# Routed experts behind attention on one core: results scattered back by token, eight late tiles moved ahead of the experts, weights split during attention

**Profile.** One profiled execution on the slowest core, in us unless ns is written; L12 is line 12 of the kernel. 1 busy time (PEld: TensorE's weight loads), 2 busy tenths in 40 slices (PEclk: granted clock), 3 DMA queues, 4 the chain that ended last, 5 costly groups with the idle time before them and its releaser, 6 DMA issues. The chain is left out here.

```text
span 1786.8 us, 34539 instructions
## 1 busy us (share of the span) xinstructions
PE 1645.2 (92%) x10888; PEld 1492.6 (84%) x10889; DVE 1046.3 (59%) x2242; ACT 826.2 (46%) x1628; POOL 497.9 (28%) x504
## 2 busy tenths in 40 slices
PE   8899999999999959897609999999999999988997
PEld 7899999999999848797508888888888888877886
DVE  6777777777778757576533333333333333338987
ACT  5566666565655545455203333333333333335553
POOL 4423223222000030654751020111022400007775
PEclk9999999999999969999859999999999999999999
DMA  3211111111011060211252121122122111114544
GB/s 113 95 43 42 42 42 45 40 47 37 25 37 36 25 230 7 89 73 60 104 192 99 53 88 56 53 91 88 54 90 90 53 53 56 53 43 122 159 144 139
DMA packets 102463, 134.34 MB, mean 75 GB/s; under 512 B 11620, under 2 KB 89572, under 8 KB 102252
## 3 DMA queue, kind: packets, MB, share of 16 engines
q1 hardware_dynamic: 85948, 86.56, 14.8%
q0 software_dynamic: 15312, 44.58, 7.5%
q10 hardware_dynamic: 1120, 2.10, 0.3%
HBM read 79.71 MB, written 53.49 MB: 75 GB/s over the span
## 5 line engine op out<-in xcount | busy, mean ns | idle before, releaser
L794 DVE TENSOR_TENSOR e_aT_lo<-e_bank,e_aT_hi 128x512 fp32r<-128x512 f32 x136 | 94.1, 692 | 239.2 <-ACT e_aT_hi L781 239.2
L757 PE MATMUL e_bank<-e_w_hi,e_xT_hi 128*128 x544 | 225.9, 415 | 0.0
L757 PE MATMUL e_bank<-e_w_hi,e_xT_lo 128*128 x544 | 214.0, 393 | 0.0
L757 PE MATMUL e_bank<-e_w_lo,e_xT_hi 128*128 x544 | 213.3, 392 | 0.0
L800 DVE TENSOR_TENSOR e_prod<-e_silu_g,e_bank 128x512 f32<-128x512 f32 x136 | 93.6, 688 | 189.9 <-PE e_bank L757 189.9
L1394 ACT ACTIVATE e_y<-e_bank 128x256 f32<-128x256 f32 x136 | 52.2, 384 | 320.8 <-PE e_bank L33 320.8
L1565 POOL DMA_INDIRECT y<-y_rows,place_i x128 | 131.7, 1029 | 218.1 <-POOLq L1253 179.4
L608 DVE TENSOR_REDUCE bmax<-s_pair 128x1 f32<-128x512 f32 (+1 forms) x192 | 166.1, 866 | 12.1 <-PE s_pair L33 9.1
L346 ACT ACTIVATE pT_hi<-t_pair 128x512 fp32r<-128x512 f32 (+1 forms) x192 | 136.0, 749 | 78.6 <-PE t_pair L470 76.8
L627 DVE TENSOR_TENSOR pT_lo<-t_pair,pT_hi 128x512 fp32r<-128x512 f32 (+1 forms) x192 | 160.1, 862 | 17.5 <-ACT pT_hi L346 15.5
L339 ACT ACTIVATE prob<-s_pair,negmax 128x1024 f32<-128x1024 f32 x128 | 141.7, 1116 | 57.1 <-DVE negmax L620 51.2
(11 more groups left out here) (294 smaller groups left out, 4562.9 us busy)
## 6 DMA issues: line engine op xcount, KB each, us to landing
e_h<-x_rows SPq DMA_DIRECT2D x136, 128.0 KB, 2.0
y_rows<-e_y SPq DMA_DIRECT2D x136, 128.0 KB, 1.7
XS<-in_x SPq DMA_DIRECT2D x32, 256.0 KB, 2.7
XR<-in_x SPq DMA_DIRECT2D x32, 256.0 KB, 2.6
x<-XR SPq DMA_DIRECT2D x32, 256.0 KB, 2.1
out<-Z SPq DMA_DIRECT2D x16, 512.0 KB
Z<-x SPq DMA_DIRECT2D x2, 2048.0 KB, 15.6
e_w_raw<-in_gate_w POOLq DMA_DIRECT2D x7, 512.0 KB, 4.2
```

The costliest lines, as they stand in the source:

```text
L757: mm = pe.matmul(out[:, 0:I], l, w, start=(c == 0 and k == 0), stop=(c == HC - 1 and k == 2))
L794: dve.tensor_tensor(flat(aT_lo, par), a_bank[:, 0:I], flat(aT_hi, par).bitcast(F32), ALU.subtract).then_inc(f.aT_lo_done, 1)
```

**Old kernel.**

| what | value |
|---|---|
| time, median of 3 runs | 1790.76 us (1788.8 to 1791.09) |
| the profiled execution's own time | 1788.52 us |
| its span in the trace | 1786.8 us |
| granted TensorE clock, mean | 0.965 |
| busy: PE, DVE, ACT, POOL | 92%, 59%, 46%, 28% |

**Computes.**

```python
x = L0_attn_x                                       # (4, 2048, 256) float32
h = _layernorm(x) * (1 + ca) + sa                   # sa, ca, ga, ... from silu(c) @ wmod, per batch
x = x + ga * attention(h)                           # one head of 128, softmax over 2048 keys
h = _layernorm(x) * (1 + cb) + sb
shared = (silu(h @ shared_gate.T) * (h @ shared_up.T)) @ shared_down.T
probs = sigmoid(h @ router_w.T + routing_bias)      # 8 experts
scores, indices = top_k(probs, 2)
scores = scores / sum(scores, axis=-1)
combined = sum over the two experts e of a token: score * (silu(h @ gate_w[e]) * (h @ up_w[e])) @ down_w[e]
x = x + gb * (shared + combined)
```

**Modification.**

- The shared and all experts' weights are split during the attention, one matrix (a piece) per group of queries: SyncE loads it, GpSimd splits it into two parts, and SyncE stores both parts in DRAM. The experts load ready parts, in 12 transfers per expert.
- Some buffers of the attention share memory with the later phases' tiles, so that the shared weights and the attention's result of two batches are loaded while the attention still runs. The statistics of the second layer norm are joined during the attention.
- The shared phase has 40 steps instead of 32: steps 32 to 39 do the shared gated block of one more tile each. The plan of the experts' blocks is made on VectorE in steps 34 to 36. The groups that are routed and sent together have 4 steps (before, 8, 8, 8, 4 and 4), and the rows are sent from where they were computed, without a copy.
- Each row carries four more columns (its token, its place, two scores). The experts weigh their own result and scatter it to the token's row by an indirect DMA from GpSimd, which now also loads the blocks. A scatter waits for the one before it.
- The last phase does 24 tiles. It reads the first result by plain transfers of 4 tiles, and the second is added to it in memory by an accumulating transfer from GpSimd's queue. Its norm's scale and shift are applied after the transposition, on ScalarE.

```diff
 # attention_phase
+            def load_piece(i):
+                if i:
+                    sp.wait_ge(piece_out, 32 * i)
+                sp.dma_start(piece_raw[:], d.matrices[i]).then_inc(piece_in, 16)
+            def store_piece(i):
+                sp.wait_ge(piece_split, 2 * i + 2)
+                o = W * (i % 3)
+                for part, src in enumerate((piece_hi[:].bitcast(F32), piece_raw[:])):
+                    sp.dma_start(d.w_parts[i // 3, :, part, o:o + W], src).then_inc(piece_out, 16)
...
             for G in range(ALL):
...
+                if 0 <= G - 2 < PIECES:
+                    store_piece(G - 2)
+                if 0 <= G - 1 < PIECES:
+                    load_piece(G - 1)
...
+                if G == NG * (NB - 1) + 3:
+                    sp.wait_ge(o_mm, NG * (NB - 1))
+                    for g in range(NG * (NB - 1) - 3, NG * (NB - 1)):
+                        sp.wait_ge(x1_out[g % 3], 16 * (g // 3 + 1))
+                    for b in d.first_half:
+                        d.load_rows(sp, b)
+                if G - 2 == PIECES:
...
+                    sp.dma_start(d.w_shared[:].bitcast(F32), d.w_parts[0].rearrange("p a n -> p (a n)")
+                                 ).then_inc(d.shared_ready, 16)
...
+            def split_piece(i):
+                pool.wait_ge(piece_in, 16 * i + 16)
+                pool.tensor_copy(piece_hi[:], piece_raw[:]).then_inc(piece_split, 1)
+                pool.wait_ge(piece_split, 2 * i + 1)
+                pool.tensor_tensor(piece_raw[:].bitcast(F32R), piece_raw[:], piece_hi[:].bitcast(F32),
+                                   ALU.subtract).then_inc(piece_split, 1)
...
 # shared_phase, TensorE (ALL is d.steps + d.extra = 40)
+            pe.wait_ge(router_split, 2)
+            pe.wait_ge(d.shared_ready, 16)
+            for n in range(ALL):
+                if n >= 2:
+                    f.pe_down(pe, n - 2, n % 2, weights)
+                if n >= 1:
+                    f.pe_turn_products(pe, n - 1, (n - 1) % 2)
+                if n + 1 < ALL:
+                    f.pe_turn_rows(pe, n + 1, (n + 1) % 2, turned_columns(n + 1))
+                if 1 <= n < STEPS:
+                    pe.wait_ge(logit_done, n)
+                f.pe_gate_up(pe, n, n % 2, weights, router(n) if n < STEPS else iter(()))
+                if n % GS == 0 and 0 < n <= STEPS:
+                    ranks(n // GS - 1)
...
 # shared_phase, VectorE
+                if n % GS == 0 and 0 < n <= STEPS:
+                    place(n // GS - 1)
+                if n % GS == GS - 1 and n < STEPS:
+                    choose(n // GS)
+                if n == STEPS:
+                    dve.tensor_copy(free_i[:], base[0:1, GROUPS, :]).then_inc(free_known, 1)
+                if n == STEPS + 2:
+                    plan_ends()
+                if n == STEPS + 3:
+                    plan_experts()
+                if n == STEPS + 4:
+                    plan_rows()
...
 # experts_phase, SyncE and GpSimd
+            for e in range(1, E):
+                if e >= 2:
+                    end = sp.value_load(d.ends_i[0:1, e - 2:e - 1], min_val=1, max_val=NBLK)
+                    hold(sp, d, f.y_mm, end)
+                for k in range(PIECES):
+                    part, o = k % 2, PIECE * (k // 2)
+                    sp.dma_start(d.w_all[:, e % 2, 3 * W * part + o:3 * W * part + o + PIECE].bitcast(F32),
+                                 d.w_parts[e + 1, :, part, o:o + PIECE]).then_inc(d.w_ready, 16)
+                    sp.wait_ge(d.w_ready, 16 * (PIECES * (e - 1) + k + 2))
...
+            def scatter(m, par):
+                if inside(m - 1, NBLK):
+                    hold(pool, d, y_sent[1 - par], 16 * half(m - 1, 1 - par) + 16)
+                hold(pool, d, f.y_out, m + 1)
+                pool.indirect_dma_start(d.y_rows, bass.IndirectOffsetOnAxis(ap=goes_to[:, par, :], axis=0),
+                                        y[:, par, :], None).then_inc(y_sent[par], 16)
             def load(m, par):
+                row = pool.value_load(d.table[0:1, 0, at(m)], min_val=0, max_val=d.all_rows - P)
+                pool.dma_start(h[:, par, :], d.x_rows[ds(row, P), :]).then_inc(h_in[par], 16)
             def step(n, par):
                 if inside(n + 2, NBLK):
+                    pool.wait_ge(ride_done, n + 1)
+                    hold(pool, d, f.xT_mm, n + 1)
                     load(n + 2, par)
                 if inside(n - 2, NBLK):
+                    scatter(n - 2, par)
...
 # last_phase (LATE is 24, C is 4 tiles, RING is 8)
+            for k, q in enumerate(order):
+                pool.wait_ge(y_in[k % RING], 16 * (turn(k) + 1))
+                pool.dma_start(slot(k), y_v[1, :, C * q:C * q + C, :], accum_op=ALU.add).then_inc(y_sum[k % RING], 16)
...
+            def load(k):
+                q = order[k]
+                sp.dma_start(slot(k), y_v[0, :, C * q:C * q + C, :]).then_inc(y_in[k % RING], 16)
```

More of the change, by code:

```diff
@@ L116, in attention_phase @@
         xr_in = [sem(f"xr_in{i}") for i in range(3)]
-        x1_out = [sem(f"x1_out{i}") for i in range(3)]
+        x1_out = d.x1_out
         silu_c, w_split = sem("silu_c"), sem("w_split")
@@ L282, in _ @@
                         output_weights(b)
+                if m >= NG + 2:
+                    split_piece(m - NG - 2)
+                for b in range(NB - 2):
+                    if m == NG * (b + 2) + 4:
+                        deviations(pool, d, b)
+            for i in range(ALL - NG - 2, PIECES):
+                split_piece(i)
+            deviations(pool, d, NB - 2)
         @block.scalar
@@ L663, in _ @@
                     residual_statistics(G - 2)
+                for b in range(NB - 1):
+                    if G == NG * (b + 1) + 2:
+                        dve.wait_ge(d.stats1_done, 2 * NG * (b + 1))
+                        join_statistics(dve, d, b)
                 if has_m(m):
@@ L737, in pe_turn_rows @@
             pe.wait_ge(f.xT_lo_done, m)
-        for c in range(streams * HC):
-            mm = pe.transpose(x_bank[:, P * c:P * c + P], rows[:, P * c:P * c + P], d.ident[:])
+        for c in range(f.columns_at(m)):
+            mm = pe.transpose(x_bank[:, P * c:P * c + P], rows(c), d.ident[:])
         mm.then_inc(f.xT_mm, 1)
@@ L805, in gated_blocks, with join_statistics, deviations, columns_of @@
     return f
[L808 to L821, removed]
+def join_statistics(dve, d, b):
+    tb = slice(d.TB * b, d.TB * b + d.TB)
+    mean = lambda k: d.stats1[:, tb, 3 * k + 1]
+    second = lambda k: d.stats1[:, tb, 3 * k + 2]
+    gap, both, squares = d.mean_gap[:, tb], d.mean_sum[:, tb], d.squares[:, tb]
+    dve.tensor_tensor(gap, mean(0), mean(1), ALU.subtract).then_inc(d.moments, 1)
+    dve.tensor_tensor(both, mean(0), mean(1), ALU.add).then_inc(d.moments, 1)
+    dve.tensor_tensor(squares, second(0), second(1), ALU.add).then_inc(d.moments, 1)
+    dve.wait_ge(d.moments, 5 * b + 3)
+    dve.scalar_tensor_tensor(out=gap, in0=gap, scalar=(d.row - 4) / 4.0, in1=gap,
+                             op0=ALU.mult, op1=ALU.mult).then_inc(d.moments, 1)
+    dve.wait_ge(d.moments, 5 * b + 4)
+    dve.tensor_tensor(squares, squares, gap, ALU.add).then_inc(d.moments, 1)
+def deviations(pool, d, b):
+    tb = slice(d.TB * b, d.TB * b + d.TB)
+    pool.wait_ge(d.moments, 5 * b + 5)
+    pool.tensor_scalar(d.mean_gap[:, tb], d.squares[:, tb], 1.0 / (d.row - 4), EPS, ALU.mult, ALU.add
+                       ).then_inc(d.rstd_done, 1)
+    pool.wait_ge(d.rstd_done, 2 * b + 1)
+    pool.tensor_tensor(d.rstd[:, tb], d.mean_gap[:, tb], d.minus_half[:], ALU.pow).then_inc(d.rstd_done, 1)
+def columns_of(parts, lo_at, o, n):
+    return lambda c: parts[:, o + n * c:o + n * c + n], lambda c: parts[:, lo_at + o + n * c:lo_at + o + n * c + n]
+def shared_phase(nc, d, x1, router_w, router_bias):
     N, H = x1.shape
-    I = shared_gate.shape[2]
+    I = d.I
     HC, IC = H // P, I // P
@@ L832, in shared_phase @@
     STEPS = d.steps
-    CHUNK = TB // 2
+    ALL = STEPS + d.extra
+    GROUPS = len(d.groups)
+    GS = STEPS // GROUPS
+    RING = d.ring
+    NBLK = d.blocks
+    W = d.piece
+    ROW = d.row
     Z, rows = d.Z, d.mod_rows
@@ L869, in shared_phase @@
[L869 to L877, removed]
+        best1, code1, best2, code2, total, gap, place2 = (
+            sb(n, [P, GS, 2], F32) for n in ("best1", "code1", "best2", "code2", "total", "gap", "place2"))
@@ L882, in shared_phase @@
         route, rank_mm, placed = sem("route"), sem("rank_mm"), sem("placed")
-        sent = [sem(f"sent{g}") for g in range(len(d.groups) - 1)]
-        z_v = x1.rearrange("(b t p) h -> b p t h", p=P, t=TB)
+        sent = [sem(f"sent{i}") for i in range(RING)]
+        free_known, padded, plan = sem("free_known"), sem("padded"), sem("plan")
         block = ctx.enter_context(nc.Block())
-        CHOSEN = 13
-        SCORED = CHOSEN + 4
+        CHOSEN = 12
+        SCORED = CHOSEN + 6
         ROUTE = SCORED + 6
-        FEW = 4
```

(159 more changed lines are left out.)

892 lines of the change are left out of this document (393 added, 499 removed).

**Forecast.** TensorE was taken to bound the kernel nearly everywhere. The terms, 42 + 14 + 39 + 8 + 5 - 39 - 7 - 8, sum to 54 us saved and a time of about 1736 us, with a range of 1705 to 1768.

**Outcome.** New time over old: 0.9641, so faster.

The changed kernel takes 1727.12 us (median of 4 runs, 1720.55 to 1728.08), against 1789.84 us before (4 runs, 1788.8 to 1791.09). The ratio is 0.9641, with a 95% interval of 0.9616 to 0.9667. The profiled execution took 1720.55 us, 6.6 us less than the median, and its span is 1719.0 us.

What follows compares the result with a forecast made beforehand.

Steps and rivals of the forecast that it cites:

- The seam before the experts: Before the experts, TensorE's 50.8 us wait for the first rows falls to about 9 as eight tiles cover it: 42 saved.
- The start of the shared phase: There TensorE's waits of 16.5 and 5.1 us fall to about 8 through early loads and joined statistics: 14 us saved.
- The eight tiles: Moved from last to shared phase at 4.92 us each: 39 us saved, 39 lost, and 7 lost to the plan on VectorE.
- The routing: In the shared phase, routing in eight groups instead of five adds stalls: 8 us lost.
- The start of the last phase: At the last phase's start, resident weights save perhaps 8 us.
- The 5 us for a low clock behind the gaps: Stretches where the clock was low behind the gaps before the experts and shared phase: 5 us saved.
- The strongest rival: In the experts, GpSimd's scatter chain stretches blocks to 5.2 us: 73 us lost, about 1810 us; chance of slower 0.10.
- The pace in the prediction: In the experts, 634/136 = 4.66 us per block, the base from which a stretch to 5.2 us was reckoned.
- the attention and the experts: Both stages should stay at their pace, the attention because the splits run where GpSimd is mostly idle; no us given.

**Why the prediction was right, and which of its terms were not.**

The prediction was 1736 us, with a range of 1705 to 1768; 1727.12 us were measured, against 1789.84 before. The main cause was named rightly: TensorE stood still before the experts, and this seam, between the last product of the shared phase and the first gate product of the experts, fell from 53.4 to 8.3 us. That is 45.1 of the 67.8 us by which the profiled execution became shorter. Two things close the seam together: the last group's 16 sends begin before TensorE is through with the shared phase, instead of 19.1 us behind it, and the eight late tiles run meanwhile. With the late tiles taken out the seam is 32.3 us and the kernel takes 1745.78 us. With the tiles kept and the rows routed and sent in four groups of eight steps, in two row buffers, the seam is 9.9 us, but the kernel takes 1746.87, because the routed steps wait for the buffers. With no late tiles and groups of eight the seam is 50.1 us and the kernel takes 1783.78, 0.3% below the kernel before.

- **The seam before the experts** was predicted to shrink by 42 us, because the late tiles cover the sends and the plan, and it shrank by 45.1. Right, but the prediction gave the whole of it to the cover. Without the late tiles the seam is already down by 21.1 us (53.4 to 32.3), and the cover takes the remaining 24.0. The 21.1 us are the earlier start of the last group's sends: in the kernel before, the sends of the group ahead ended at 892.2, the experts' program began at 903.3, and only there did the last 16 sends begin, at 904.1. The plan and the split of the first weights ran beside them and ended before them.
- **The start of the shared phase** was predicted to give 14 us, and gave 14.7 (24.0 to 9.3 us between the last product of the attention and the first gate product). Right.
- **The eight tiles were predicted to cost what they save**, 39 us on either side, with 7 more for the plan. Between the changed kernel without them and with them, the end of the shared phase grows by 42.9 us (11.9 to 54.8) and the last phase shrinks by 37.8 (164.0 to 126.2), so the exchange alone costs 5.1. Right. What the tiles bring is the cover, and half of them bring nearly all of it: with four late tiles the kernel takes 1728.84 us.
- **The routing was the term that failed.** The prediction held that eight groups instead of five add stalls and cost 8 us more, since seven waits for the split products had cost 22.1 us before. From the first to the last router product the profiled execution became 12.6 us shorter; 6.5 of them are idle time of TensorE, and the other 6.1 are a higher granted clock, which the kernel with four late tiles did not have in the same steps (the last section). The two longest of the old waits, of 7.02 and 8.25 us, weren't the routing's: ScalarE stood still for 9.8 and 11.0 us because it had to copy into a row buffer whose 32 sends weren't done, and TensorE's wait was the end of that chain. Four buffers of four steps come free in time. With two buffers of eight steps VectorE waits 13.8 and 12.6 us for the sends, the routed steps take 234.9 us (from the first to the last router product) instead of 211 to 217, and the kernel loses 19.8 us. The stalls that the prediction thought of did come: without those two, the waits for the split products in the routed steps were four with 5.4 us, and are seven with 14.2, which is 8.8 more. What the prediction left out are the 15.3 us of those two, which the buffers gave back.
- **The start of the last phase** was predicted to give 8 us, and lost 2.3. The ready weights did help: from the first transposition to the first gate product it takes 1587.7 - 1584.8 = 2.9 us, and took 1612.2 - 1606.5 = 5.7. But TensorE now waits 9.3 us for the phase to begin. The last scatter leaves GpSimd at 1577.9, and the next stage's first instruction starts at 1584.1, 6.2 us later; before, the last store left SyncE at 1603.1, and the next stage began at 1605.0. That the scatter's landing is what fills these 6.2 us was not tried by itself.
- **The 5 us for a low clock behind the gaps** are not seen. Behind the seam before the experts TensorE began again at 936.0 us, and the granted clock was 0.50 and 0.56 from 936 to 940 and from 940 to 944, and then 1.00. In the changed kernel it began at 905.6, and the clock was 0.50 and 0.88 from 908 to 912 and from 912 to 916, and then 1.00. The stretch at the lower level is nearly as long as it was.
- **The strongest rival did not come.** A block of the experts was said to stretch to 5.2 us if GpSimd's chain of load, scatter and wait became the limit. The experts took 666.7 us instead of 663.6; where these 3.1 us come from is open. GpSimd's groups of instructions in the changed kernel show the slack (busy us, mean ns, idle time before them and what ended it):

```profile
L1409 POOL DMA_INDIRECT y_rows<-e_y,goes_to x136 | 137.0, 1007 | 83.0 <-issue 63.8 <-ACT e_y L1439 8.9 <-DMA y_rows<-e_y,goes_to 7.0
L1414 POOL DMA_DIRECT2D e_h<-x_rows x136 | 75.1, 552 | 402.9 <-PE e_bank L788 372.0 <-issue 30.9
```

Before its loads GpSimd was idle for 372.0 us in waiting for TensorE, 2.7 us in each of 136 blocks, and before its scatters only 7.0 us in all for the scatter ahead. The pace in the prediction, 634/136 = 4.66 us, was wrong: that stretch doesn't hold all blocks. From the first gate to the last down product a block took 663.6/136 = 4.88 us before and takes 4.90 now. A stretch to 5.2 us would thus have cost 44 us, and not 73; nothing else hung on the error.

- **The return of the results by token had no term of its own.** By the tile it seems to bring nothing: the last phase took 169.1/32 = 5.28 us per tile, and takes 126.2/24 = 5.26. But the kernel without late tiles does the same 32 tiles in it and takes 164.0 us, 5.1 less than the kernel before. There TensorE had waited for VectorE's products in the last phase:

```profile
PE l_bank L747 <- DVE l_prod L800: 8.6, 9, 1.9
```

This wait is 0.6 us without the late tiles, and VectorE is busy for 104.77 of the 160 us from 1580 to 1740, where it was busy for 143.28 of those from 1620 to 1780. So it is most likely work taken off VectorE that shortened the phase. Whether it is the weighing of the results that moved to the experts, the norm's scale and shift that moved to ScalarE, or another part of the change, was not tried.

That the predicted time was only 9 us too high is in part luck, since errors in both directions cancel. The gain was put too low for the routing (by 14 to 21 us), for the eight tiles and the last phase together (by 8) and for the two seams (by 4); it was put too high for the start of the last phase (by 10), for the clock (by 5) and for the attention and the experts, which took 0.9 and 3.1 us more and were said to keep their pace.

**What to carry to other kernels.**

A phase that waits for the last batch of a slow sender is shortened in two ways that overlap: make the last batch small, and have work that depends on none of it to run meanwhile; as much as covers the sends is enough (here four tiles, and the next four brought 1.7 us). Sends that stand in the next stage's program also wait for that stage to begin (here 11.9 us behind the sends ahead). Where a wait recurs at group ends, follow it back over the engines that were in order behind a full buffer before it is put down to the work that stands beside it. Compare a stage at equal work before its change is called useless: by the tile the last phase looked unchanged, and with the same 32 tiles it was 5.1 us shorter.

**What was not expected of the hardware.**

The granted clock came back at different times behind the same idle stretch. In the windows of the changed kernel's profile at the start of the shared phase (us, TensorE busy and its instructions, granted clock, DMA share, GB/s):

```profile
636.00:640.00 4.00, 3.15 (x15) 0.94 1.07 357
640.00:644.00 4.00, 4.00 (x27) 1.00 1.09 348
```

and in the kernel with four late tiles, whose program is the same up to there, followed by its whole stretch from the first to the last router product:

```profile
640.00:644.00 4.00, 3.15 (x13) 0.50 1.09 348
644.00:648.00 4.00, 4.00 (x18) 0.66 1.09 350
```

```profile
634.80:852.00 217.20, 202.11 (x1354) 0.94 0.30 104
```

In one the clock was back at its upper level by 640 us, in the other it stayed at 0.50, which is 1.2 GHz, until some time behind 644, though TensorE was busy in both. The routed steps took 211.0 us in the first and 217.2 in the second, between the first and last router products. TensorE was idle for 15.0 and 15.1 us of them, so the difference is its busy time, 195.96 against 202.11 us, and the kernel before had 202.08. That is about what separates the profiled execution of the changed kernel (1720.55 us, mean granted clock 0.985) from its other three (1726.37 to 1728.08 us, 0.979 to 0.981), of which no trace was kept. In the two kernels with groups of eight, the clock was back early in the one (0.83 from 636 to 640) and late in the other (0.50 to 648). So of the 12.6 us by which the routed steps became shorter in the profiled executions, some 6 most likely belong to this and not to the change. The Trainium skill says of the clock, in "TensorE: Matmul & The Clock Gate" (the section "Part 1: The HAM clock gate"), that a hardware monitor sets the clock by how busy the engine has lately been; the fall agrees (from 624 to 628 and from 628 to 632 us TensorE was busy for 0.97 and 1.11 of 4 us, and the granted clock was 0.78 and then 0.50), and the two different returns behind the same work are not explained by anything that these runs show.

An indirect send of 128 rows keeps GpSimd for 0.96 us, and the next one starts 0.30 us later: 16 sends back to back are thus 20 us, and 32 are 41 us. The last group took 22.2 us with 16 sends and 41.2 with 32 in the two kernels without late tiles. The Trainium skill, in "DMA: Bandwidth & Descriptors" (the section "SWDGE vs HWDGE vs iDMA"), says that descriptors of transfers issued by GpSimd are computed there in software; these rows agree, since GpSimd is busy for each send, and they don't show what it does meanwhile. The experts' loads of 130.0 KB from that queue landed after 2.4 us in the median. The same page (the section "Anatomy of one DMA") gives a fit for a transfer on this path, 2.0 us plus the bytes at 436 GB/s, by which the estimate is 2.3 us; the measured 2.4 us is close to it.
